# Moving the bias parts from VectorE to ScalarE and GpSimd, and the query weights' parts behind the table of waves

**Trace summary.** The page is one execution under the profiler, slowest core; times in us unless marked ns, Lnnn a source line. Parts: engine busy times, 40 slices in busy tenths (PEclk is TensorE's granted clock), DMA queues, the critical chain, the costliest instruction groups (busy, mean ns, idle before and its releaser), DMA issues.

```text
span 950.4 us, 14111 instructions
## 1 busy us (share of the span) xinstructions
PE 839.9 (88%) x4958; PEld 558.4 (59%) x4958; DVE 697.9 (73%) x1577; ACT 606.6 (64%) x926; POOL 276.0 (29%) x294
## 2 busy tenths in 40 slices
PE   5655769999999987999999999999999999999365
PEld 4554638888888875555555555555555555554154
DVE  5997958988888872577777877777778777755453
ACT  5887846733444461687786776877867768766133
POOL 3444046630565562011112121111122221111300
PEclk9886979999999977999999999999999999999765
DMA  6459966401232116223023042231231421000199
GB/s 190 136 172 231 236 167 221 162 1 44 82 120 75 57 53 163 51 85 91 13 87 101 11 146 59 77 98 21 88 109 31 136 70 43 7 1 21 52 382 361
DMA packets 58542, 101.03 MB, mean 106 GB/s; under 512 B 6422, under 2 KB 37194, under 8 KB 58344
## 3 DMA queue, kind: packets, MB, share of 16 engines
q1 hardware_dynamic: 38936, 50.91, 18.1%
q0 software_dynamic: 13664, 38.93, 14.3%
q10 hardware_dynamic: 5872, 10.29, 2.8%
HBM read 51.76 MB, written 53.47 MB: 111 GB/s over the span
## 4 chain that ended last, share of the span: by engine, by line
PE 67%; DVE 8%; DMA 7%; issue 4%; ACT 3%; POOL 2%; SPq 0%; POOLq 0%; ACTq 0%; DVEq 0%
PE banks L1352 24%; PE banks L1369 24%; DMA y_in<-token_y 4%; PE banks L1252 3%; PE banks L1313 3%; DMA slot_rows<-ut,slot 2%; PE banks L1382 2%; PE banks L1336 2%; DVE hi L860 2%; PE banks L1179 2%; POOL slot_rows L482 2%; PE banks L1187 2%; ACT ut L543 2%; PE banks L1305 1%; PE banks L1244 1%
## 5 line engine op out<-in xcount | busy, mean ns | idle before, releaser
L1352 PE MATMUL banks<-x_hl,w_hl 128*128 128x480 f16 x1152 | 264.8, 366 | 0.0
L1369 PE MATMUL banks<-h_hl,w_hl 128*128 128x480 f16 x1152 | 264.2, 366 | 0.5 <-DVE y L1102 0.5
L493 POOL DMA_INDIRECT token_y<-y_rows,number x96 | 107.4, 1119 | 424.0 <-DVE y_rows L1120 405.1
L1093 DVE TENSOR_TENSOR h_hl<-h,h_hl 128x480 f16<-128x480 f32 x192 | 125.7, 655 | 132.8 <-ACT h L647 128.7
L646 ACT ACTIVATE h_hl<-banks,b_here,units 128x480 f16<-128x480 f32 x192 | 144.2, 751 | 122.2 <-PE banks L1352 120.0
L1369 PEld LDWEIGHTS banks<-h_hl,w_hl 128*128 128x128 f16 x1152 | 112.6, 98 | 121.4 <-issue 1.5
L1352 PEld LDWEIGHTS banks<-x_hl,w_hl 128*128 128x128 f16 x1152 | 112.9, 98 | 105.6 <-issue 0.5
L647 ACT ACTIVATE h<-banks,b_here,units 128x480 f32<-128x480 f32 x192 | 142.9, 744 | 0.0
L482 POOL DMA_INDIRECT slot_rows<-ut,slot x72 | 79.5, 1105 | 82.1 <-DVE slot L983 65.7
L1313 PE MATMUL banks<-wv,fc 128*128 128x256 f32 x288 | 73.4, 383 | 0.0
L1179 PE MATMUL banks<-ident,work 128*128 128x128 f32 x288 | 45.2, 309 | 20.9 <-DMA work<-in_x 8.1
(11 more groups left out here) (157 smaller groups left out, 1376.6 us busy)
## 6 DMA issues: line engine op xcount, KB each, us to landing
w_raw<-in_w SPq DMA_DIRECT2D x16, 1024.0 KB, 6.2
slot_rows<-ut POOLq DMA_DIRECT2D x8, 1590.0 KB, 25.3
rows<-slot_rows SPq DMA_DIRECT2D x24, 496.9 KB, 6.9
work<-in_x SPq DMA_DIRECT2D x18, 512.0 KB, 3.8
token_y<-ut POOLq DMA_DIRECT2D x6, 1536.0 KB, 7.2
y_in<-token_y SPq DMA_DIRECT2D x18, 512.0 KB, 12.3
out_dram<-planar ACTq DMA_DIRECT2D x18, 512.0 KB, 6.6
ut<-in_inv SPq DMA_DIRECT2D x18, 96.0 KB, 2.9
```

The source lines that it names most:

```text
L493: pool.indirect_dma_start(out=token_y[:, :], out_offset=bass.IndirectOffsetOnAxis(number[m % PAIR][:, j:j + 1], 0), in_=y_rows[m % 2][:, j ...
L1093: dve.tensor_tensor(part[:, 1, :], h32[f % 2][:, :], part[:, 0, :], ALU.subtract).then_inc(h_lo, 1)
L1352: last = pe.matmul(o, w1_hl[b][:, wp, u, f * P:(f + 1) * P], x_hl[m % 2][:, xp, u, :], start=n == 0, stop=n == 5)
L1369: last = pe.matmul(banks[:, 3 + u, 0:STEP], w2_hl[b][:, wp, f, u * P:(u + 1) * P], part[:, hp, :], start=f == 0 and wp + hp == 0, stop=f = ...
```

**Old kernel.**

| | before |
|---|---|
| time, median of 3 runs | 952.2 us (951.77 to 952.55) |
| the profiled execution | 952.13 us, span 950.4 us |
| TensorE busy | 839.9 us (88%) |
| VectorE busy | 697.9 us (73%) |
| ScalarE busy | 606.6 us (64%) |
| GpSimd busy | 276.0 us (29%) |
| mean granted clock of TensorE | 0.935 of full speed |

**Computes.**

```python
def _conv1x1(x, w, b):
    return jnp.einsum('oc,bchw->bohw', w, x) + b[None, :, None, None]
FQ = jnp.broadcast_to(_freq_filter(fuse[0], 'high_pass'), fuse.shape)   # quantise, FFT, mask, inverse, abs
fuse_Query = _conv1x1(FQ, Wq, bq)      # its maximum over pixel groups gives the mask
fuse_Value = _conv1x1(fuse, Wv, bv)
return fuse_Value + fuse_Value * mask
```

**Change tried.** VectorE no longer makes the biases' parts: ScalarE makes `bias_hi`, `ones2` and the first row of `biases`, GpSimd makes the difference between them. These operations stand in ScalarE's program ahead of its first function, and so ahead of the first chunk that it keeps. The query weights' parts and the copy of the value weights move from ahead of the sums to behind the table of waves; since the second square of chunk 0 is written over the raw weights, it now waits for them.

```diff
         @block.gpsimd
             pool.wait_ge(made, MADE)
+            pool.wait_ge(bias_steps, 1)
+            pool.tensor_tensor(biases[:, :, :], bias_raw[:, :, :], bias_hi[:, :, :], ALU.subtract).then_inc(bias_low, 1)
...
         @block.scalar
+            act.wait_ge(consts_loaded, 16 * CONSTS)
+            act.activation(bias_hi[:, :, :], bias_raw[:, :, :], ACT.Copy).then_inc(bias_steps, 1)
             act.wait_ge(made, MADE)
+            act.activation(ones2[:, :], ones1[:, :], ACT.Copy).then_inc(bias_steps, 1)
+            act.wait_ge(bias_low, 1)
+            act.activation(biases[0:1, :, :], bias_hi[0:1, :, :], ACT.Copy).then_inc(bias_steps, 1)
             act.activation(spare[:, :], eps[:, :], ACT.Sqrt).then_inc(spared, 1)
...
             def square(k, m, over):
                 hold(act, waved, k + 1, held)
                 act.activation(work_uc[m][:, :, :], banks[:, 0:2, :], ACT.Square).then_inc(squared, 1)
+                if k == 0:
+                    act.wait_ge(const_v, 3)
...
         @block.vector
-            def split_biases(k, m, over):
-                if isinstance(k, int) and k == 0:
-                    dve.wait_ge(consts_loaded, 16 * CONSTS)
-                    dve.tensor_copy(bias_hi[:, :, :], bias_raw[:, :, :]).then_inc(const_v, 1)
-                    dve.wait_ge(const_v, 1)
-                    dve.tensor_tensor(biases[:, :, :], bias_raw[:, :, :], bias_hi[:, :, :], ALU.subtract
-                                      ).then_inc(const_v, 1)
-                    dve.wait_ge(const_v, 2)
-                    dve.tensor_copy(biases[0:1, :, :], bias_hi[0:1, :, :]).then_inc(const_v, 1)
-                    dve.wait_ge(made, MADE)
-                    dve.tensor_copy(ones2[:, :], ones1[:, :]).then_inc(const_v, 1)
-                    dve.wait_ge(const_v, 4)
...
-            unrolled(NCH, 2, [(1, split_biases), (1, x_sums), (3, greatest), (1, x_gather), (3, smallest),
+            unrolled(NCH, 2, [(1, x_sums), (3, greatest), (1, x_gather), (3, smallest),
...
-            dve.tensor_copy(wq_hl[:, 0, :, :], w_qv[:, :, 0:C]).then_inc(const_v, 1)
-            dve.wait_ge(const_v, 5)
-            dve.tensor_tensor(wq_hl[:, 1, :, :], w_qv[:, :, 0:C], wq_hl[:, 0, :, :], ALU.subtract).then_inc(const_v, 1)
-            dve.tensor_copy(wv[:, :, :], w_qv[:, :, C:]).then_inc(const_v, 1)
             dve.wait_ge(dft_done, NCH)
...
             dve.tensor_copy(waves[:, :, :, :].rearrange("k r u c -> k (r u c)"),
                             banks[0:3 * PART, 6, 0:256].bitcast(F16)).then_inc(waves_ready, 1)
+            dve.tensor_copy(wq_hl[:, 0, :, :], w_qv[:, :, 0:C]).then_inc(const_v, 1)
+            dve.wait_ge(const_v, 1)
+            dve.tensor_tensor(wq_hl[:, 1, :, :], w_qv[:, :, 0:C], wq_hl[:, 0, :, :], ALU.subtract).then_inc(const_v, 1)
+            dve.tensor_copy(wv[:, :, :], w_qv[:, :, C:]).then_inc(const_v, 1)
...
         @block.tensor
             def query(k, m, over):
                 if isinstance(k, int) and k == 0:
                     pe.wait_ge(const_v, CONST_V)
+                    pe.wait_ge(bias_steps, 3)
```

More of the change, by code:

```diff
@@ L284, in program @@
         sum_kept = sem("sum_kept")
+        bias_steps = sem("bias_steps")
+        bias_low = sem("bias_low")
         const_v = sem("const_v")
@@ L311, in program @@
         gate_out = banks[:, 6, 0:CT * E].rearrange("p (t e) -> p t e", e=E)
-        MADE, CONSTS, TABLES, CONST_V, ROUTED, PLACED = 11, 2, 4, 7, 8, 6
+        MADE, CONSTS, TABLES, CONST_V, ROUTED, PLACED = 11, 2, 4, 3, 8, 6
         BLANKS = (ROWS // P + NT) // BLANK
```

**Predicted.** The prediction took VectorE as the first stage's limit once the first chunks are through, so ScalarE's late start is not caught up. It summed 3.2 - 0.7 = +2.5 us and predicted 954.6 us, range 952.4 to 956.4.

**Outcome.** Change in run time: +0.29%.

| | before | after |
|---|---|---|
| time, median of 22 runs | 952.21 us (948.43 to 955.74) | 955.33 us (950.87 to 957.72) |
| ratio, 95% interval | | 1.0029, 1.0019 to 1.0040 |
| the profiled execution | 952.13 us, span 950.4 | 953.82 us, span 952.0 |
| VectorE busy | 697.9 us | 697.0 us |
| ScalarE busy | 606.6 us | 609.1 us |

The change makes the kernel slower by about 2.8 us (0.29% of 952.21, interval 1.8 to 3.8 us); the two medians differ by 3.1. The profiled execution of after is one of its faster ones, 1.5 us under its median, so its span alone would tell too little; what follows reads the trace stage by stage.

The account below looks back on a forecast made before the run.

Parts of the forecast that it names:

- The delay of the first keep: Kernel start: ScalarE's bias work and its wait for GpSimd delay keeping chunk 0 by 2.7 us, likelier 4.0 with the table load.
- The slack of the first chunks: Chunks 0 to 2: a first keep 4.0 us late moves VectorE's reciprocal of chunk 1 by about 3.2, 2.7 by 1.9.
- Not caught up in the stage: First stage after that reciprocal: VectorE is the limit, next idle 0.72 us before 78.38, so the shift stays.
- VectorE's relief at the start is worth nothing: Kernel start: taking the biases off VectorE gains nothing, because its 1.38 us wait for chunk 1's deviation ends with ScalarE.
- 0.7 us back at the sums: Ahead of the table of waves: VectorE reads sums at 121.76, though TensorE ends them at 120.95; about 0.7 us returns.
- The moved copies are free: Behind the table of waves: the moved copies fall into VectorE's idle time and cost nothing.
- Sum: Whole kernel: 3.2 - 0.7 = +2.5 us, or +1.2 with the table load early.
- The strongest way to the other side: Rival: first chunks' slack and loads of x absorb ScalarE's delay, leaving the sums' gain, 951.5 us; no separate chance given.

**Why the prediction was right.**

The main cause of the loss is that ScalarE keeps the first chunk of `x` 3.98 us later (12.03 instead of 8.05), because the bias parts stand ahead of that keep in its program. A kernel with only the bias parts moved took 955.22 us, ratio 1.0033 (1.0021 to 1.0046); one with nothing moved and only that keep held up by 3.73 us took 956.75 us beside 952.04, ratio 1.0049 (1.0030 to 1.0068). The forecast was 954.6 us, slower; 955.33 was measured.

- **The delay of the first keep: forecast 2.7 us of work plus 1.28 for a table load, 4.0 together; measured 3.98.** The pieces fit: 0.63 for the high part, 1.27 on GpSimd against 1.25 forecast, 0.83 for the first row and the root against 0.8. The way in which the load got onto the path was missed, and that it came to the same price is luck. The forecast had the one load of before standing behind the wait for the biases. In the trace that load is still hidden (3.77 to 5.05), and there is a second one, at 10.62, ahead of the root. The first function in program order had become a copy, and the table loaded for it was not kept for the root. With the root put ahead of the copies the second load was gone, the first keep came at 10.59 and the end of the first stage 1.49 us earlier; the time, 954.33 us with ratio 1.0016 (1.0004 to 1.0029), went the same way but is not clear of the changed kernel's interval. The Trainium skill (ScalarE: Activation LUTs, What ACT_TABLE_LOAD costs) gives 1.283 us for the load and about 1.38 us more for a drain. The load agrees with this trace; the drain does not show: the activation before ends at 10.61, the load starts at 10.62, and the root starts at 11.92. The measured price here is 1.3 us.
- **The slack of the first chunks: forecast 0.8 of 4.0 us taken up; measured 0.6 of 3.98.** The end of the first stage (the first range scalar on VectorE) moved from 84.83 to 88.20, 3.37 us against 3.2 forecast. The forecast took this from the reciprocal of chunk 1 and had VectorE as the limit from there on, and both steps missed, in opposite directions. The reciprocal moved by 2.71 us and not by 3.2; but the first keep of `fc` moved by 3.37 (15.61 to 18.98), and behind the reciprocal VectorE waited another 0.59 us for it. That the two misses nearly cancel is luck. The size is also no finer than about 0.4 us: with only the weights' parts moved, which touches nothing of this stage, its end came 0.51 us later for a first keep 0.10 late.
- **Not caught up in the stage: right.** Once the first chunks are through, VectorE works without a gap until 0.72 us before its work on the second last chunk of `fc`, in both kernels. A keep 7.55 us late moved the end of the stage by 7.20.
- **VectorE's relief at the start is worth nothing: right.** It stood idle until 13.07 us.
- **0.7 us back at the sums: 0.77 at that place, 0.54 by the first wave.** VectorE's read follows the end of the sums by 0.04 us instead of 0.81. Behind it TensorE's four transposes took 0.66 us instead of 0.42, at a granted clock of 0.50 in that stretch (126 to 128 us), the lower level of 1.2 GHz; before they ran ahead of the clock's fall, at 1.00. With the root first they took 0.42 again, and 0.67 us came back. On which side of the fall they land does not follow the change: they took 0.66 also with the keep held up by four or by eight copies and nothing moved.
- **The moved copies are free: right on VectorE, yet the time did not show a gain.** With the weights' parts moved alone the kernel took 953.27 us beside 952.61, ratio 1.0006 (0.9989 to 1.0024). Its trace has 0.53 us saved ahead of the first wave and 1.08 lost in the query stage (first wave to mask), where the third wave waited 3.16 us for its 96 KB of table, 1.95 more than the 1.21 that it waited for ScalarE before. The load was issued at the same time in both (126.60 and 126.62), but landed after 6.2 us with the DMA engines at a share of 1.00 in the 2 us behind its issue, and after 3.2 before, at 0.52. In the changed kernel it landed after 3.8 (0.58). Where only the biases had moved, with the weights in their old place, it landed after 4.7 (1.00) and the wave waited 1.73, so the weights' move is not needed for the wait. Whether the move makes a long landing likelier stays open: with the weights moved it was 3.8, 6.2 and 6.4 us, with them in their old place 3.2 to 4.7, one execution each.
- **Sum.** 3.37 - 0.54 = 2.83 us at the first wave (127.53 against 124.70). The ratio of the times, 1.0029, is 2.8 us, but its interval reaches from 1.8 to 3.8, so that the two agree to a tenth says little. The forecast's own terms, 952.2 + 2.5, give 954.7 and not 954.6.

What lies between does not add up in one trace: the changed kernel lost another 0.62 us in the query stage, where TensorE's clock was at 0.50 until about 142.5 us, 3.7 us behind the first query matmul, and before rose at about 138, 2.0 us behind it. It gained 1.68 us between the mask and the last expert matmuls (663.77 us against 665.45). That second span lies between 663.67 and 666.72 us in all seven traces, without order in what was changed, so I read it as the spread of single executions; its cause stays open. The query stage took 90.92 to 92.26 us in the three kernels with the weights' parts moved and 90.30 to 91.20 in the four without, which overlap, so the 0.62 is not shown to come from the move. The strongest way to the other side, that the delay is taken up and 951.5 us are left, did not come about, as the 3.37 us show.

**What to carry to other kernels.**

Work taken from the engine that paces a stage is worth nothing where that engine waits anyway, and it costs nearly in full (3.37 of 3.98 us here) where it lands ahead of the first instruction of an engine that feeds the pipeline; look at who is idle in that very stretch, not at the shares of the span. Count what a new order does to the activation tables: a cheap copy ahead of the first root brought a second load of 1.28 us, and moving one line took it off the path. When a stage runs at one engine's pace, a delay of its fill goes through to its end, and the size can be read from the last thing for which the pacing engine waits while the pipeline fills.

**What the runs showed of the hardware.**

- A table load of 1.28 us can be followed by a second one for another function 5.6 us later, though one table served copies, squares and roots up to 352 us in the kernel before, and in the kernel with the root first one load was enough too.
- The same load of 96 KB, ahead of the third wave, landed after 3.2 to 6.4 us in the seven traces. It took 3.2 where the DMA engines' busy share was 0.52 in the 2 us behind its issue, 4.1 at 0.83, and 4.7 and 6.2 at 1.00; with 6.2 it held the wave up by 3.16 us; the median of its queue in that kernel, 3.5 us, hides this.
- Small operations change their price with the granted clock of their stretch: the same four transposes took 0.42 us ahead of its fall and 0.66 behind it, so a saving ahead of them came through short by 0.24.
